# Norm of the two-head layer in its last rounds, unread products in the first spans, and the gated layer's end in staggered pieces

**Profile.** The page is one execution under the profiler, slowest core; times in us unless marked ns, Lnnn a source line. Parts: engine busy times, 40 slices in busy tenths (PEclk is TensorE's granted clock), DMA queues, the critical chain, the costliest instruction groups (busy, mean ns, idle before and its releaser), DMA issues. The chain is left out here.

```text
span 3818.9 us, 47962 instructions
## 1 busy us (share of the span) xinstructions
PE 3193.3 (84%) x16668; PEld 2031.0 (53%) x16668; DVE 1811.1 (47%) x4896; ACT 1460.4 (38%) x2774; POOL 476.6 (12%) x500
## 2 busy tenths in 40 slices
PE   5888879899996699999999999999975445336998
PEld 2244445577774455655665566555544345335675
DVE  8999243889975332112111111211153443356895
ACT  4566023679996221111111111101122223432697
POOL 3000000000000000000000000000006777770000
PEclk9999989879998899999999999999985555555799
DMA  5344523110100422121120211122014121112200
GB/s 154 120 138 158 204 104 140 76 70 36 39 1 1 172 108 86 55 80 51 61 82 26 86 55 80 51 84 82 1 58 132 45 52 45 29 29 93 90 33 18
DMA packets 109776, 288.71 MB, mean 76 GB/s; under 512 B 24363, under 2 KB 83342, under 8 KB 100222
## 3 DMA queue, kind: packets, MB, share of 16 engines
q1 hardware_dynamic: 93430, 263.50, 18.5%
q0 software_dynamic: 16112, 22.15, 2.6%
HBM read 233.10 MB, written 52.48 MB: 75 GB/s over the span
## 5 line engine op out<-in xcount | busy, mean ns | idle before, releaser
L2491 PE MATMUL psum<-gate_adj,parts 128*128 128x384 f16 (+1 forms) x5400 | 908.2, 330 | 21.2 <-PEq L136 14.3
L2491 PEld LDWEIGHTS psum<-gate_adj,parts 128*128 128x128 bf16 x5400 | 528.1, 98 | 396.2 <-issue 30.5
L2058 PE MATMUL psum<-gat_h,gat_pair 128*128 128x129 f32 (+1 forms) x3750 | 597.3, 300 | 9.2 <-DVE gat_pair L1866 8.2
L2058 PEld LDWEIGHTS psum<-gat_h,gat_pair 128*128 128x128 f32 (+1 forms) x3750 | 482.6, 198 | 131.0 <-issue 92.3
L1394 POOL DMA_INDIRECT edge_rows<-edge_table,src_idx x440 | 428.9, 975 | 195.7 <-issue 133.8
L1866 DVE SCALAR_TENSOR_TENSOR gat_pair<-gat_above,gat_adj 128x512 f32<-128x512 f32 (+3 forms) x525 | 327.4, 624 | 132.5 <-PE psum L2058 107.6
L2567 DVE SCALAR_TENSOR_TENSOR gate_work<-psum,bhh,gate_work 128x384 f32<-128x384 f32 (+1 forms) x80 | 50.1, 626 | 694.6 <-PE psum L2454 664.7
L1973 ACT ACTIVATE gat_above<-psum,gat_as 128x512 f32<-128x512 f32 (+3 forms) x525 | 330.1, 629 | 69.7 <-PE psum L2046 68.7
L1964 ACT ACTIVATE psum<-gat_ad_rows,gat_as 128x512 f32<-128x512 f32 (+3 forms) x525 | 334.9, 638 | 16.9
L1821 DVE SCALAR_TENSOR_TENSOR gat_acc<-gat_adj,gat_q,gat_acc 128x512 f32<-128x512 f16 (+3 forms) x497 | 329.1, 679 | 0.0
L760 DVE TENSOR_SCALAR count_hot<-iota_hot,keyt 128x400 f16<-128x400 f16 x806 | 258.8, 321 | 9.6 <-PE psum L810 9.6
(11 more groups left out here) (465 smaller groups left out, 3689.7 us busy)
## 6 DMA issues: line engine op xcount, KB each, us to landing
gate_adj<-adj SPq DMA_DIRECT2D x35, 2400.0 KB, 8.1
adj<-count_stage SPq DMA_DIRECT2D x403, 100.0 KB, 1.7
gat_adj<-adj SPq DMA_DIRECT2D x8, 3200.0 KB, 11.3
gcn_adj<-adj SPq DMA_DIRECT2D x8, 2400.0 KB, 8.7
edge_place<-row_scratch SPq DMA_DIRECT2D x40, 352.0 KB, 3.6
gate_adj<-adj SPq DMA_DIRECT2D x5, 2800.0 KB, 8.9
gcn_adj<-adj SPq DMA_DIRECT2D x4, 3200.0 KB, 9.9
edge_rows<-edge_table,src_idx POOLq DMA_INDIRECT x440, 2.4
```

The costliest lines, as they stand in the source:

```text
L2058: mm = e.matmul(ps[0:p, b, a:a + D + 1], pair[:, g % 2, i * P:i * P + p], h1[:, hi, h, :], start=hi == 0 and i % 3 == 0, stop=hi == NT - 1 ...
L2491: mm = e.matmul(ps[:, f, 0:hi - lo], now[:, t, m, f, :], cols[:, i % 2, 0:(hi - lo) // W, t * W:(t + 1) * W], start=t == 0 and m == 0, sto ...
```

**Timings so far.**

| | before |
|---|---|
| median of 3 runs | 3815.85 us |
| profiled execution, its own time | 3820.7 us |
| its span | 3818.9 us |
| TensorE busy | 3193.3 us (84%) |
| TensorE weight loads busy | 2031.0 us (53%) |
| VectorE busy | 1811.1 us (47%) |
| ScalarE busy | 1460.4 us (38%) |
| GpSimd busy | 476.6 us (12%) |
| mean granted TensorE clock | 0.876 |

**Computes.**

```python
h = jnp.maximum(_layernorm(x, axis=-1), 0.0)
# gcn (L1), then two-head attention over the edges, mean of the heads, and:
h = jnp.mean(out, axis=1) + b
x = x + silu(_layernorm(h, ln_gamma, ln_beta))
h = jnp.maximum(_layernorm(x, axis=-1), 0.0)
# gated layer (L2): five rounds of gates, then the dense end of 384 -> 256 -> 128:
y = relu(concatenate([h5, h]) @ l0_w.T + l0_b)
x = x + relu(y @ l1_w.T + l1_b)
h = jnp.maximum(_layernorm(x, axis=-1), 0.0)
# L3: projected to 8 heads x 8 and their attention terms, attention by edges,
# elu, then one-head attention over the dense adjacency
x = x + gat2(elu(gat1(h @ W_map + b_map)))
```

**Patch.**

- The two-head norm: in the last span's 50 rounds VectorE also takes bias, statistics, scaling, gamma and beta of tiles 0 to 20 (`SpansNorm`), and ScalarE one square root; TensorE issues 8 unread products in each of the four rounds behind the root. `finish` is left with tiles 21 to 24, SiLU and the addition by four pieces, and takes the statistics that the gated layer's norm reads.
- Unread products: 16 ahead of the first span's rows instead of 24 behind them; 5 instead of 2 a round in the single-head layer's lead of 18 rounds; 2 a round while the second span is set up.
- The gated layer's start: the store `away` is queued behind the second part of the split.
- The gated layer's end: seven pieces of up to 512 columns go through eight staggered steps (two dense stages, turn, addition and statistics, norm, turn back, projection, table store) inside the same block that makes the edges' tables; the store of the places is issued ahead of the table's, and `edge_attend` starts with the table made.

```diff
...
+class SpansNorm:
+    TILES = 21
+    BIAS, STAT, MERGE, SPREAD, ROOT, INVERSE, SCALE = 3, 4, 15, 18, 20, 22, 24
...
+    def pair(self, n):
+        return slice(2 * n, min(self.TILES, 2 * n + 2))
+    def add_bias(self, e, y, at):
+        return e.scalar_tensor_tensor(y[:, at, :], y[:, at, :], 0.5, over_nodes(self.bias[:], at.stop - at.start), ALU.mult, ALU.add)
+    def scale_tile(self, e, y, t):
+        return e.tensor_scalar(y[:, t, :], y[:, t, :], self.scale[:, t:t + 1], self.shift[:, t:t + 1], ALU.mult, ALU.add)
+    def make_shift(self, e, at):
+        return e.scalar_tensor_tensor(self.shift[:, at], self.both[:, at, 0], -1.0, self.scale[:, at], ALU.mult, ALU.mult)
+    def vector(self, e, r, y, kept, spans_kept):
+        pairs = -(-self.TILES // 2)
+        done = slice(0, self.TILES)
+        if self.BIAS <= r < self.BIAS + pairs:
+            if r == self.BIAS:
+                e.wait_ge(kept, spans_kept)
+            self.add_bias(e, y, self.pair(r - self.BIAS)).then_inc(self.biased, 1)
+        if self.STAT <= r < self.STAT + pairs:
+            at = self.pair(r - self.STAT)
+            e.wait_ge(self.biased, r - self.STAT + 1)
+            for t in range(at.start, at.stop):
+                inst = e.bn_stats(out=self.stats[:, t, :], in_=y[:, t, :])
+            inst.then_inc(self.stated, 1)
+        if self.MERGE <= r < self.MERGE + 3:
+            e.wait_ge(self.stated, pairs)
+            for t in range(7 * (r - self.MERGE), 7 * (r - self.MERGE) + 7):
+                inst = e.bn_aggr(out=self.both[:, t, :], in_=self.stats[:, t, :])
+            inst.then_inc(self.merged, 1)
+        if r == self.SPREAD:
+            e.wait_ge(self.merged, 3)
+            e.tensor_scalar(self.scale[:, done], self.both[:, done, 1], EPS, None, ALU.add).then_inc(self.spread, 1)
+        if r == self.INVERSE:
+            e.wait_ge(self.rooted, 1)
+            e.reciprocal(self.scale[:, done], self.scale[:, done]).then_inc(self.inverse, 1)
+        if r == self.INVERSE + 1:
+            e.wait_ge(self.inverse, 1)
+            self.make_shift(e, done).then_inc(self.shifted, 1)
+        if self.SCALE <= r < self.SCALE + self.TILES:
+            n, step = divmod(r - self.SCALE, 3)
+            three = slice(3 * n, 3 * n + 3)
+            if step == 0:
+                e.wait_ge(self.shifted, 1)
+                self.scale_tile(e, y, 3 * n)
+                self.scale_tile(e, y, 3 * n + 1)
+            if step == 1:
+                self.scale_tile(e, y, 3 * n + 2).then_inc(self.scaled, 1)
+                e.wait_ge(self.scaled, n + 1)
+                e.tensor_tensor(y[:, three, :], y[:, three, :], over_nodes(self.gamma[:], 3), ALU.mult).then_inc(self.sloped, 1)
+            if step == 2:
+                e.wait_ge(self.sloped, n + 1)
+                e.tensor_tensor(y[:, three, :], y[:, three, :], over_nodes(self.beta[:], 3), ALU.add).then_inc(self.moved, 1)
+    def scalar(self, e):
+        e.wait_ge(self.spread, 1)
+        e.sqrt(self.scale[:, 0:self.TILES], self.scale[:, 0:self.TILES]).then_inc(self.rooted, 1)
...
+                    if norm and g >= (nu - 1) * total:
+                        norm.vector(e, g - (nu - 1) * total, y, kept, (nu - 1) * heads)
...
+                    if norm and g == (nu - 1) * total + norm.ROOT:
+                        norm.scalar(e)
...
+                e.wait_ge(copied, staged)
+                self.keep_busy(e, ps[:, 3, :], 16)
                 rows(0)
                 lower(0)
                 lower(1)
                 lower(2)
-                e.wait_ge(copied, staged)
-                self.keep_busy(e, ps[:, 3, :], 24)
                 for g in range(every):
                     if g and g + 2 < every:
                         lower(g + 2)
                     if 0 < g <= lead:
+                        self.keep_busy(e, ps[:, 3, :], 2 if heads == 2 else 5)
+                    elif 0 <= g - first_after(1) < span_items + 4:
                         self.keep_busy(e, ps[:, 3, :], 2)
+                    if norm and norm.ROOT < g - (nu - 1) * total <= norm.ROOT + 4:
+                        e.wait_ge(kept, (nu - 1) * heads)
+                        self.keep_busy(e, ps[:, 3, :], 8)
...
+        own = ExitStack()
+        norm = SpansNorm(self, own, (g, b, bias))
+        nc = self.nc
         def finish(y):
-            last = ExitStack()
-            for lane, lo, hi in self.lanes:
-                at, wide = slice(lo, hi), over_nodes(bias[:], hi - lo)
-                lane.op("v", lambda e, at=at, wide=wide: e.scalar_tensor_tensor(y[:, at, :], y[:, at, :], 0.5, wide,
-                                                                                ALU.mult, ALU.add))
-            self.layer_norm(last, y, y, g[:], b[:])
-            for lane, lo, hi in self.lanes:
-                at = slice(lo, hi)
-                lane.op("v", lambda e, at=at: e.tensor_tensor(self.x[:, at, :], self.x[:, at, :], y[:, at, :], ALU.add))
-            self.run_lanes()
-            last.close()
+            steps, eased, added = norm.steps, norm.eased, norm.added
+            rest = slice(norm.TILES, NT)
+            pieces = (slice(0, 7), slice(7, 14), slice(14, norm.TILES), rest)
+            with nc.Block() as block:
+                @block.vector
+                def _(e):
+                    norm.add_bias(e, y, rest).then_inc(steps, 1)
+                    e.wait_ge(steps, 1)
+                    for t in range(rest.start, NT):
+                        inst = e.bn_stats(out=norm.stats[:, t, :], in_=y[:, t, :])
+                    inst.then_inc(steps, 1)
+                    e.wait_ge(steps, 2)
+                    for t in range(rest.start, NT):
+                        inst = e.bn_aggr(out=norm.both[:, t, :], in_=norm.stats[:, t, :])
+                    inst.then_inc(steps, 1)
+                    e.wait_ge(steps, 3)
+                    e.tensor_scalar(norm.scale[:, rest], norm.both[:, rest, 1], EPS, None, ALU.add).then_inc(steps, 1)
+                    e.wait_ge(norm.rooted, 2)
+                    e.reciprocal(norm.scale[:, rest], norm.scale[:, rest]).then_inc(steps, 1)
+                    e.wait_ge(steps, 5)
+                    norm.make_shift(e, rest).then_inc(steps, 1)
+                    e.wait_ge(steps, 6)
+                    for t in range(rest.start, NT):
+                        inst = norm.scale_tile(e, y, t)
+                    inst.then_inc(steps, 1)
+                    wide = NT - rest.start
+                    e.wait_ge(steps, 7)
+                    e.tensor_tensor(y[:, rest, :], y[:, rest, :], over_nodes(g[:], wide), ALU.mult).then_inc(steps, 1)
+                    e.wait_ge(steps, 8)
+                    e.tensor_tensor(y[:, rest, :], y[:, rest, :], over_nodes(b[:], wide), ALU.add).then_inc(steps, 1)
+                    def stat(i):
+                        e.wait_ge(added, i + 1)
+                        for t in range(pieces[i].start, pieces[i].stop):
+                            e.bn_stats(out=self.stats_2[:, t, :], in_=self.x[:, t, :])
+                    for i, at in enumerate(pieces):
+                        e.wait_ge(eased, i + 1)
+                        e.tensor_tensor(self.x[:, at, :], self.x[:, at, :], y[:, at, :], ALU.add).then_inc(added, 1)
+                        if i:
+                            stat(i - 1)
+                    stat(len(pieces) - 1)
+                @block.scalar
+                def _(e):
+                    e.wait_ge(steps, 4)
+                    e.sqrt(norm.scale[:, rest], norm.scale[:, rest]).then_inc(norm.rooted, 1)
+                    e.wait_ge(norm.moved, norm.TILES // 3)
+                    for i, at in enumerate(pieces):
+                        if i == 3:
+                            e.wait_ge(steps, 9)
+                        e.activation(y[:, at, :], y[:, at, :], ACT.Silu).then_inc(eased, 1)
...
-        self.layer_norm(first, self.x[:], h)
+        self.layer_norm(first, self.x[:], h, taken=self.stats_2)
...
+            lane.op("v", lambda e, at=at: e.tensor_tensor(h[:, at, :], h[:, at, :], parts[0][:, at, 0, 0, :], ALU.subtract))
+            lane.op("a", lambda e, at=at: e.copy(parts[0][:, at, 1, 0, :], h[:, at, :]))
             with lane.together():
                 lane.dma("s", away[1, :, live], state[:, 0, live])
-                lane.op("v", lambda e, at=at: e.tensor_tensor(h[:, at, :], h[:, at, :], parts[0][:, at, 0, 0, :], ALU.subtract))
-            lane.op("a", lambda e, at=at: e.copy(parts[0][:, at, 1, 0, :], h[:, at, :]))
-            lane.op("v", lambda e, at=at: e.tensor_tensor(parts[0][:, at, 2, 0, :], h[:, at, :], parts[0][:, at, 1, 0, :],
-                                                          ALU.subtract))
+                lane.op("v", lambda e, at=at: e.tensor_tensor(parts[0][:, at, 2, 0, :], h[:, at, :], parts[0][:, at, 1, 0, :],
+                                                              ALU.subtract))
...
+                def hide(q):
+                    lo, hi = pieces[q]
```

(181 more changed lines are left out.)

88 lines of the change are left out of this document (32 added, 56 removed).

**Effect.** Faster: a run takes 1.4% less time than it did.

The changed kernel takes 3764.28 us (median of 8 runs, 3756.86 to 3768.75); the kernel before takes 3814.87 us in its 8 runs. The ratio is 0.9862, with a 95% interval of 0.9846 to 0.9877: 1.4% faster. The forecast was 3767 us.

The account below looks back on a forecast made before the run. Bounds: VectorE's serial norm at the two-head end, TensorE's low clock in the dense layers, a nearly serial chain at the gated end. Terms -18+4-3-9-23 = -49 gave 3767 us, range 3738 to 3792.

Parts of the forecast that it names:

- The term for the unread products: Dense layers, two low-clock stretches: more products ahead hold the clock, up to 10 us less each, else 10 more; taken as 9 less.
- the hedge: Dense layers' unread products: 9 us less taken between holding the clock and only adding up to 10 us in all.
- the bound of 10 us a stretch: Dense layers' two low-clock stretches, VectorE busy 37 of 50 and 48 of 60 us: each loses up to 10 us.
- The two-head layer's end: From bias to end of statistics, 33.9 us: 16 remain outside, 18 less; about 4 back, later store frees about 3.
- a later store: Two-head layer's end: the later store, called that of the places, frees about 3 us.
- The reading from a wait: Two-head layer's last rounds: VectorE waits 0.89 of 1.52 us for TensorE, so 21 of 25 tiles' norm fits nearly free.
- the estimate of 16 us outside: Two-head layer's end, behind the rounds: four last tiles' chain 7 us, addition 3.6, statistics 5; 16 us remain.
- the 4 given back: Two-head layer's last rounds: two changes of ScalarE's function table and 32 unread products cost about 4 us.
- The gated layer's end: Addition into x to first gather, 48.2 us nearly all serial: staggered, products end near 2836, some 24 us follow; 23 less.
- VectorE's idle 17.5 of 40 us: Gated layer's end: the staggered norm and projection run beside the products in this idle time; part of the 23 less.
- The strongest way to the other side: Products on the path at lower clock (+24 us), staggered pieces waiting, clock falling among MLP's products: 3838 us; slower had chance 0.02.

**Why the prediction was right in its sum and wrong in its parts.**

The sum forecast was 49 us less, 3767 us; the medians give 50.6 us less, 3764.28 us (ratio 0.9862, 0.9846 to 0.9877). Two terms were off by 22 and 8 us in opposite directions, and in the traces 6.5 us were lost at places that the change does not touch, so part of the closeness is luck.

**The main cause: the unread products, through TensorE's clock.** They are matmuls whose product nobody reads: 16 ahead of the first span's rows of work instead of 24 behind them, 2 a round while the second span is set up, and 5 instead of 2 a round in the single-head layer's first 18 rounds. With all of them put back as before and the rest of the change kept, the kernel took 3795.39 us, 31.1 us more than the changed kernel (23.9, if each is measured against the kernel before that ran beside it). By stages they are worth 18.6 us in the first two spans of the two-head layer (139.0 us in the kernel before and with the products put back, 120.4 in the changed one) and 12.2 in those of the single-head layer (80.2 us in the kernel before, 84.0 with the products put back, 68.0 in the changed one). In the kernel before the granted clock fell to half at 758.3 us, after 9.3 us in which TensorE was busy for 7.90, and stayed there to 806.1 us; a round of the second span then took 2.02 us where it takes 1.13 at 2.4 GHz. In the changed kernel TensorE was busy 9.24 of the 9.40 us that answer to them, the clock did not fall there, and VectorE is the bound by busy time (118 of 120 us). Which products do it: without the two a round while the second span is set up, the fall came back, the two spans took 129.6 us and the kernel 3773.54. Of eight traces the five with these products have no such fall, the three without them have it. With 2 instead of 5 a round in the single-head lead its two spans took 96.3 us and the kernel 3778.11; in the eight traces they took 67.8 to 71.0 us with 5 a round and 80.2 to 96.3 with 2. With the 24 put back behind the first rows the kernel took 3764.34 us: where that block stands, and whether it has 16 or 24, makes no difference.

**The term for the unread products was the mis-sized one.** It put 9 us down, between two outcomes: up to 10 us less in each of two stretches if the products hold the clock, up to 10 us more in all if they don't; how 9 follows from these it doesn't say. By stages it measured 30.8. Two steps failed. The first is the hedge: the clock was held in both layers, and the time that the products add does not show (VectorE was busy for 118.0 of 120.4 and 66.3 of 68.0 us with them in place). The second is the bound of 10 us a stretch, which two windows of 50 and 60 us gave by VectorE's idle time in them, 12.6 and 11.6 us. These windows held 41.7 and 34.8 us of low stretches that lasted 47.8 and 41.0. Over all of the two first spans VectorE was idle for 18.6 and 12.9 us, and in the changed kernel for 2.4 and 1.8: 16.2 and 11.1 us of the gain. The other 2.4 and 1.1 are the same work of VectorE done in less busy time. The spans behind them took 287.5 and 179.3 us in both kernels, so nothing was given back later.

**The two-head layer's end** was forecast as 18 us gained, 4 given back in the last rounds and 3 gained by a later store: 17. (The forecast calls it the store of the places; what the change queues later at this point is the store `away` of the gated layer's start.) It measured 19.2: the gap went from 67.7 to 45.3 us and the last span from 74.4 to 77.6. With the norm put back behind the rounds the kernel took 3777.65 us, 13.4 more than the changed kernel (6.2, each against the kernel before beside it, which is within the noise), and the gap, which the trace gives to the tenth, was 63.1 us; so 17.8 us of the gap are the norm's and 4.6 the store's. The reading from a wait was right: VectorE's 0.89 us of waiting in each round held the work of 21 tiles, and about 0.4 are left in a round that has such work. So were the estimate of 16 us outside (13.9 measured) and the 4 given back (3.2). That cost lies at the square root and behind it: the round with the root took 3.37 us instead of 1.52, and three shortly behind it 1.89, 2.31 and 2.31. ScalarE's timeline in the changed kernel shows why:

```profile
1150.73 1.28 ACT L447 ACT_TABLE_LOAD   x1
1152.02 0.22 ACT L447 ACTIVATE norm_scale<-norm_scale 128x21 f32<-128x21 f32 x1
1152.15 0.62 ACT L2022 ACTIVATE psum<-gat_ad_rows,gat_as 128x448 f32<-128x448 f32 x1
1152.79 1.28 ACT L2031 ACT_TABLE_LOAD   x1
...
1161.66 0.63 ACT L2031 ACTIVATE gat_above<-psum,gat_as 128x448 f32<-128x448 f32 x1 [1.00 <-PE psum L2106]
```

There are two loads of a function table, 1.28 us each, for one root of 0.22 us, and in rounds behind it ScalarE waits 1.00 us for TensorE, which has 8 unread products (1.05 us) in front. The Trainium skill (ScalarE activation tables: per-element evaluation and per-set limits, section What a function is on this engine) says that functions of different sets are one table load of 1283 ns apart; this trace agrees, with 1.28 us.

**The gated layer's end** was forecast as 23 us less and measured 14.9 (137.4 to 122.5 us). The forecast had the last dense product end where it did before, 52 us behind the first, and put 24 us from there to the first gather. It ended at 2812.4 us, 62 us behind the first (2750.6), and 22.5 us later came the first gather (2834.88): the second part was right, the first 10 us short. VectorE of the changed kernel, timeline:

```profile
2790.59 0.24 DVE L2420 COPY fold<-psum 128x80 f32<-128x80 f32 x1 [5.31 <-PE psum L2517]
...
2793.65 1.65 DVE L310 TENSOR_SCALAR tables_place_r<-tables_rows,tables_win 59x128 f32<-59x128 f32 x8 [0.27 <-issue]
...
2804.52 0.22 DVE L326 COPY tables_any<-tables_any_f 59x128 f32<-59x128 f32 x1
2804.66 0.67 DVE L2590 TENSOR_TENSOR x<-x,psum 128x512 f32<-128x512 f32 x1
```

TensorE of the changed kernel, timeline:

```profile
2805.48 0.63 PE L2478 MATMUL psum<-ident,y 128*128 128x128 f32 x4 [2.79 <-DVE x L2590]
...
2811.39 1.03 PE L2468 MATMUL psum<-y,l 128*128 128x64 f32 x4
...
2816.56 0.68 PE L367 MATMUL psum<-ident,tables_rows 59*128 59x59 f32 x8 [1.48 <-issue]
```

VectorE works 11 us on the edges' places in one block, and the fourth piece's addition, with the products and additions that follow it, waits behind it. That looked like the cause, but it is not the order: with the block cut into five parts, spread behind the later pieces, the last dense product ended at 2802.9 us, the transposes of the tables then waited 5.58 us for the last part of the places, and the stage took 122.8 us, the kernel 3762.65. VectorE has all of the places and all of the additions to do ahead of those transposes in either order, and in the kernel with five parts it was busy 17.16 of the 17.94 us before them. The failed step is the one that counted on VectorE's idle 17.5 of 40 us: the additions, statistics and places that must be done come late, one behind the other. The idle time lies ahead of them. VectorE stood still for 5.31 us before 2790.59, and the rows that the places are worked out from were fetched by transfers of which GpSimd issued the last at 2786.55; with the 3.6 us that such a transfer took to land, they were there at about 2790 us by estimate, so the places could not have filled that wait. Behind the transposes passed 18.3 us in the changed kernel (2816.56 to 2834.88) and 18.9 in the one with five parts. That VectorE's sum of work ahead of the transposes is the bound is read from the traces; no run lessened it. Nor did a run test the tail behind them, in which the granted clock was 0.56 (2815 to 2835 us).

**The strongest way to the other side** (3838 us: unread products on the path, hand-overs that eat the gated end's gain, a fall of the clock among the dense products) did not come. The clock was 1.00 from 2766 to 2800 us, among the products.

**What to carry to other kernels.**

Where TensorE is nearly all busy at half clock, look at the rounds ahead of it: here they left it idle for 1.4 of 9.3 us, and a few unread matmuls put there gave 30.8 us, more than either restructuring of the work (19.2 and 14.9). Size such a gain from the whole extent of the low clock and from the engine that bounds the rounds at the high level, not from a window. An engine's wait in every round was room for the next stage's work. But where two chains meet in one step, as at the transposes here, spreading one of them moved only the wait: the step and what follows it have to be measured as one tail.

**What the runs showed of the hardware that was not expected.**

- The clock fell, at 758.3 us in the kernel before, after 9.30 us in which TensorE was busy for 7.90, with 0.54 and 0.46 us as its longest listed waits; in the 18 us ahead of those it was busy throughout (731 to 749 us, clock 1.00).
- How long it then stays low differs, though TensorE is nearly all busy: in the two-head layer 47.8 us (busy 47.80) with the old unread products and 30.7 us (busy 30.61) with only the second span's left out, though the later work is the same; in the single-head layer 41.0 us in the kernel before and 95.6 us (busy 94.57) with 2 unread products a round in the lead. The whole times of that last kernel lie between 3768.44 and 3790.63 us, with mean granted clocks of 0.886 and 0.878.
- 54 more matmuls in the single-head lead show no cost: with them the two spans took 68.0 us, of which VectorE was busy 66.3; without them 96.3 us in the trace, and the median was 13.8 us higher (6.6, each against the kernel before beside it).
